# Four graph layers on one core: turns written out, another order ahead of them, and one maximum moved

## The chip, the cores and the metric

The kernel runs on one core of a Trainium2 chip. The metric is device time in microseconds (us), as the median over runs. Before the change it is 2304.39 us over three runs (2303.77 to 2307.83). The engines of the core are called PE (matmuls), PEld (its weight loads), DVE (vector), ACT (scalar), POOL (here it issues the gathers) and SP (it issues the other transfers).

## The reference

There are B = 8 batches of N = 1024 nodes with C = 128 features, and an adjacency matrix of N x N for each batch. Four layers follow each other, each with a normalization ahead of it and a sum behind it:

```
h = max(layernorm(x), 0); x = x + L0(adj, h)    # feature maxima over the first 25 neighbours, then a linear layer and relu
h = max(layernorm(x), 0); x = x + L1(h, adj)    # attention, one head, elu behind it
h = max(layernorm(x), 0); x = x + L2(h, adj)    # attention, four heads of 32 features
h = max(layernorm(x), 0); x = x + L3(h, adj)    # attention, one head

L0:  idx = the first 25 neighbours of each node;  agg = max over h[idx];  relu([h, agg] @ W + b)
L1:  e = where(adj > 0, leaky_relu(s1[i] + s2[j]), -9e15);  softmax over j;  times h W
```

## The kernel before

A batch is cut into T = 8 tiles of 128 nodes, and `turn(b)` carries one batch through the end of layer 0 and through the three attention layers. Beside them it prepares the next batch's layer 0: the adjacency tile is loaded (SP, `load_adj`), cast (ACT, `cast_mask`), turned (PE, `turn_mask`), kept (ACT, `keep_mask`), ranked (PE, `rank`, ACT, `keep_rank`), marked near (DVE, `mark_near`), coded (PE, `make_codes`) and listed (DVE, `list_sets`, which writes `index`). POOL then gathers by the list: in `gather` (L476) a tile takes 23 indirect transfers, 15 in the first batch. DVE takes the maximum of what came (`take_maximum`, L596 and L600). `gathered` has three slots, so the gathers of tile t wait for the maximum of tile t - 3. The neighbours past the 23rd (or 15th) come by matmuls with one-hot matrices: DVE's `pick` makes one (L632), PE's `unit` multiplies (L1312), DVE's `fold` takes the maximum (L645). The first batch has 20 such units, each later one four.

What is gathered is a table in DRAM. It is made for all eight batches ahead of the first turn, in a ring of two buffers: ACT normalizes (`norm_sets`, L1215), DVE builds maxima over sets of four nodes (`build_sets`, L612 and L615), SP stores (`store_table`, L390), and the next `norm_sets` in the same buffer waits for the store.

The order of the work is written by hand for each engine: a list of calls ahead of the turns, and in the turns small tables that say at which layer and which step i of its sums (`(layer, i)`) a piece for the next batch is done. `MAXIMA` is one of them: `{(1, 2): 0, (1, 7): 1, (2, 3): 2, (2, 7): 3, (2, 14): 4, (3, 1): 5, (3, 7): 6}`; tile 7's maximum stands in `turn` itself. `beside` carries them out. Each engine runs the turns 0 to 5 in a loop of its own (`Fori`), with the batch number in a register, from which the value of each wait on a semaphore is made; the turns 6 and 7 are written out behind it with numbers. `more` says that there is a next batch, `more2` that there is one behind it. DVE counts its own steps in `chain_done`, which `step.restart()` waits for and clears at the end of each turn in the loop.

A turn begins on DVE with L884 (the output of layer 0 for tiles 0 to 3), which waits for PE's L1344. The pieces that the prediction follows at the end of layer 1 are `list_sets`, the maximum at (1, 7), the last pair of sums (L824 on), `norm` (L526 to L519), ACT's normalization (L1046), PE's transposes (L1325) and PE's unit (L1312) ahead of them. In layer 2 `mark_edges` (L719) waits for ACT's `rough_edges` (L1107).

## Time and profile before

| | us |
|---|---|
| median of three runs | 2304.39 |
| the profiled execution | 2302.73 |
| its span, first to last instruction | 2301.0 |
| busy: PE, DVE, POOL, ACT | 1601.7, 1614.5, 1513.5, 1059.4 |
| chain that ended last, shares: PE, DVE, issue, ACT, POOL | 37%, 30%, 13%, 11%, 6% |

The span is cut best where something stands once in each turn. The last reduction of tile 7's maximum (L600) starts at 247.64, 514.23, 780.17, 1046.58, 1312.66, 1578.88, 1841.54 and 2094.26 us. In a line of the timeline the time in brackets is what the engine was idle ahead of the instruction, and the name behind the arrow is what came last before it started; "issue" means that the profile shows nothing that it waited for. The clock is that granted to PE as a share of 2.4 GHz.

### The profile page before, as it was taken

How to read it: one execution, taken by the hardware profiler on the slowest of the kernel's cores; microseconds unless marked ns; L12 is line 12 of the kernel's file. 1: busy time of each engine (PE TensorE's matmuls, PEld its weight loads, DVE VectorE, ACT ScalarE, POOL GpSimd, SP SyncE). 2: the span in 40 equal slices, each digit the busy share in tenths (PEclk: the TensorE clock that was granted, in tenths of full speed). 3: DMA queues.
4: the chain of work that ended last, by engine and by line, in shares of the span. 5: the costliest groups of instructions: out<-in, count | busy, mean ns of one | idle time of the engine just before them, and what ended most of it. 6: DMA issues, size and time to landing. Idle time of an engine off the chain costs nothing.

```text
span 2301.0 us, 51683 instructions
## 1 busy us (share of the span) xinstructions
PE 1601.7 (70%) x20012; PEld 1239.5 (54%) x20053; DVE 1614.5 (70%) x4038; ACT 1059.4 (46%) x2129; POOL 1513.5 (66%) x1422
## 2 busy tenths in 40 slices
PE   4787586775687666874867766875768757775676
PEld 2343364564475554663655654754546644754565
DVE  4675777766877677776777578766777767775564
ACT  3222537524555346444374345543374445543463
POOL 4765677767777677767777677776777677872000
PEclk7888778877888778886888877987788868876787
DMA  6344332333223332233322333233322342121000
GB/s 204 91 153 185 93 78 54 66 77 95 59 54 78 80 84 58 58 77 85 69 54 68 70 95 68 45 78 80 85 55 59 77 94 50 43 60 25 1 3 10
DMA packets 95008, 167.62 MB, mean 73 GB/s; under 512 B 26514, under 2 KB 59924, under 8 KB 92692
## 3 DMA queue, kind: packets, MB, share of 16 engines
q0 software_dynamic: 45056, 92.36, 19.1%
q1 hardware_dynamic: 49684, 71.65, 9.4%
q8 instruction: 172, 2.82, 0.5%
q14 instruction: 96, 0.79, 0.1%
HBM read 142.94 MB, written 20.97 MB: 71 GB/s over the span
## 4 chain that ended last, share of the span: by engine, by line
PE 37%; DVE 30%; issue 13%; ACT 11%; POOL 6%; DMA 2%; SPq 1%; DVEq 0%; ACTq 0%; POOLq 0%
PE ps_acc L1487 11%; POOL gathered L476 6%; ACT edges L1107 5%; PE ps_acc L1433 4%; PE ps_s L1285 4%; PE ps_acc L1312 4%; DVE edges L707 3%; PE ps_acc L1495 3%; PE ps_x L1397 3%; DVE part L783 2%; DVE gathered L596 2%; DVE edges L719 2%; ACT cols L1169 2%; PE ps_acc L1500 2%; PE ps_acc L1285 1%
## 5 line engine op out<-in xcount | busy, mean ns | idle before, releaser
L476 POOL DMA_INDIRECT gathered<-h_table,index x1408 | 1511.0, 1073 | 572.5 <-issue 448.5
L1487 PE MATMUL ps_acc<-part,edges 128*128 128x129 bf16 x6144 | 444.2, 236 | 189.1 <-DVE edges L710 189.1
L1487 PEld LDWEIGHTS ps_acc<-part,edges 128*128 128x128 bf16 x6144 | 403.3, 105 | 222.4 <-DVE edges L710 179.6
L1495 PE MATMUL ps_acc<-part,edges 128*128 128x66 bf16 x6144 | 308.9, 198 | 121.1 <-DVE edges L719 114.4
L1169 ACT ACTIVATE cols<-ps_acc,t_neg 128x33 f32<-128x33 f32 (+1 forms) x384 | 127.2, 337 | 548.1 <-PE ps_acc L1487 381.7
L1495 PEld LDWEIGHTS ps_acc<-part,edges 128*128 128x128 bf16 x6144 | 272.6, 101 | 139.5 <-DVE edges L719 84.4
L1500 PE MATMUL ps_acc<-npart,mask 128*128 128x66 bf16 x3072 | 273.4, 200 | 0.0
L1107 ACT ACTIVATE edges<-ps_x,s_steep 128x1024 bf16<-128x1024 f32 x224 | 235.9, 1119 | 61.6 <-PE ps_x L1397 58.2
L719 DVE TENSOR_TENSOR edges<-edges,mask 128x1024 bf16<-128x1024 bf16 x224 | 144.6, 689 | 59.7 <-ACT edges L1107 58.5
L1046 ACT ACTIVATE h<-xc,shift,rstd 128x128 f32<-128x128 f32 x192 | 79.0, 483 | 208.9 <-DVE shift L519 208.9
L1500 PEld LDWEIGHTS ps_acc<-npart,mask 128*128 128x128 bf16 x3072 | 170.5, 101 | 0.0
L1325 PE MATMUL ps_x<-ident,h 128*128 128x128 f32 x256 | 73.5, 352 | 128.3 <-ACT h L1046 124.4
L596 DVE TENSOR_TENSOR gathered<-gathered 128x768 f32<-128x768 f32 (+3 forms) x128 | 159.2, 1244 | 2.2
L824 DVE TENSOR_TENSOR cols<-cols 128x258 f32<-128x258 f32 (+1 forms) x128 | 46.1, 360 | 138.9 <-ACT cols L1169 126.5
L1107 ACT ACTIVATE edges<-ps_s,s_steep 128x1024 bf16<-128x1024 f32 x128 | 137.7, 1207 | 0.0
L1169 ACT ACTIVATE cols<-ps_acc,t_pos 128x33 f32<-128x33 f32 (+1 forms) x384 | 126.8, 337 | 0.0
L1312 PE MATMUL ps_s<-edges,h_part 128*128 128x512 bf16 x483 | 123.6, 418 | 4.3 <-issue 3.6
L1325 PEld LDWEIGHTS ps_x<-ident,h 128*128 128x128 f32 x256 | 37.9, 157 | 163.4 <-ACT h L1046 120.3
L1433 PE MATMUL ps_acc<-wr,hT 128*128 128x131 f32 (+1 forms) x384 | 112.6, 457 | 10.2 <-ACT wh L1128 9.6
L1285 PE MATMUL ps_s<-near,minus_one 128*128 128x256 bf16 x700 | 113.0, 296 | 5.2 <-ACT ranks L1080 5.1
L1063 ACT ACTIVATE near<-ps_mask 128x1024 bf16<-128x1024 bf16 x64 | 66.0, 1031 | 93.1 <-PE ps_mask L1273 93.1
L1433 PEld LDWEIGHTS ps_acc<-wr,hT 128*128 128x128 f32 x384 | 89.1, 311 | 28.7 <-ACT wh L1128 26.7
(163 smaller groups left out, 2721.3 us busy)
## 6 DMA issues: line engine op xcount, KB each, us to landing
adj_in<-in_adj_dram SPq DMA_DIRECT2D x64, 512.0 KB
gathered<-h_table,index POOLq DMA_INDIRECT x1408
h_table<-edges SPq DMA_DIRECT2D x16, 1024.0 KB, 5.0
edges<-in_x_dram SPq DMA_DIRECT2D x8, 512.0 KB, 5.1
x_next<-h_table SPq DMA_DIRECT2D x32, 128.0 KB
h<-h_table SPq DMA_DIRECT2D x32, 128.0 KB, 3.1
x_next<-in_x_dram SPq DMA_DIRECT2D x8, 512.0 KB
out_dram<-xc SPq DMA_DIRECT2D x16, 256.0 KB, 4.9
```

The lines of the kernel that those rows point to most:

```text
L476: nc.gpsimd.indirect_dma_start(out=gathered[:, t % SLOTS, k * C:(k + 1) * C], out_offset=None, in_=rows, in_offset=bass.IndirectOffsetOnAx ...
L596: step(nc.vector.tensor_tensor(rows[:, 0:pairs, :], rows[:, 0:pairs, :], rows[:, left - pairs:left, :], ALU.max))
L719: ins = nc.vector.tensor_tensor(edges[:, g, t, :], edges[:, g, t, :], mask[:, t, :], ALU.min)
L1107: nc.scalar.activation(edges[:, g, t, :], s1_row(k).rearrange("p a n -> p (a n)"), ACT.Relu, bias=s2_steep[:, at:at + 1], scale=STEEP).the ...
L1169: ins = nc.scalar.activation(halves[:, i % 4, s, g * D1:(g + 1) * D1], acc[:, g, s, :], ACT.Copy, scale=e[:, at:at + 1])
L1285: ins = nc.tensor.matmul(dst[:, r % 2, j % 2 * 2 * P:(j % 2 + 1) * 2 * P].rearrange("p (t n) -> p t n", t=2), minus_one[:, 0:1].to_broadca ...
L1312: ins = nc.tensor.matmul(unit_bank(b, u), h0_part[:, k, j, :], one_hot(b, half, u)[:, j, :], start=(j == k == 0), stop=(j == T - 1 and k = ...
L1325: ins = nc.tensor.transpose(ps_x[:, half, t % 4 * P:(t % 4 + 1) * P], src[:, t, :], ident[:, :])
L1433: nc.tensor.matmul(o, hT[:, t * P:(t + 1) * P], wr[layer][:, :], start=True, stop=True)\
L1487: ins = nc.tensor.matmul(acc[:, side * D1:(side + 1) * D1], edges[:, 2 * side, j, t * P:(t + 1) * P], part[:, k, at:at + D1], start=(j == ...
L1495: nc.tensor.matmul(acc[:, g * 2 * D1:(g + 1) * 2 * D1], edges[:, g0 + g, j, t * P:(t + 1) * P], part[:, k, at:at + 2 * D1], start=(j == g ...
L1500: ins = nc.tensor.matmul(acc_v[:, :, 1, :], mask[:, j, t * P:(t + 1) * P], npart[:, k, at:at + HG * D1].rearrange("p (h d) -> p h d", h=HG ...
```

## The change

Three things change. First, `Fori`, `restart` and the tests whether b is a number are gone: each engine runs `for b in range(B)`, so all eight turns are written out and each wait has a constant. Second, ahead of the turns the calls stand in another order on DVE, ACT, PE and SP: on DVE lists and maxima come earlier, on ACT the casts and ranks of tiles 6 and 7 come ahead of `norm_sets(1)`, and the last maximum and list no longer stand at the end. A memset of a part of `gathered` is gone. Third, in `MAXIMA` tile 1 goes from (1, 7) to (2, 0). The places left out below change the same test in the same way.

```diff
--- before.py
+++ after.py
@@ -35,12 +35,6 @@
     def settle(self, n=None):
         self.eng.wait_ge(self.sem, self.n if n is None else n)
-
-    def restart(self):
-
-        self.settle()
-        self.eng.sem_clear(self.sem)
-        self.n = 0
 def graph_layers(nc, x, adj, w0, b0, w1, a1, w2, b2, a2, w3, a3, out):
@@ -103,7 +97,7 @@
     NEAR = {(1, 4): (4, 5), (2, 9): (6, 7), (3, 5): (8, 9)}
     CODES = {(1, 5): 4, (2, 10): 6, (3, 6): 8}
     LISTS = {(1, 0): 3, (1, 6): 4, (2, -1): 5, (2, 11): 6, (3, -1): 7, (3, 6): 8}
-    MAXIMA = {(1, 2): 0, (1, 7): 1, (2, 3): 2, (2, 7): 3, (2, 14): 4, (3, 1): 5, (3, 7): 6}
+    MAXIMA = {(1, 2): 0, (2, 0): 1, (2, 3): 2, (2, 7): 3, (2, 14): 4, (3, 1): 5, (3, 7): 6}
     ONE_HOTS = {(1, 5): 0, (2, -1): 1, (2, 10): 2, (2, 12): 3}
     UNIT_MAXIMA = {(2, -1): 0, (3, 0): 3}
     HALF_NORMS = ((1, 6), (2, 13))
@@ -121,7 +115,7 @@
     def is_first(b):
-        return isinstance(b, int) and b == 0
+        return b == 0
     def units(b, n):
...
@@ -431,20 +425,17 @@
             load_adj(0, 7)
             load_x(0)
             load_adj(1, 0)
-            for b in (1, 2):
-                store_table(b)
             load_adj(1, 1)
-            for b in (3, 4, 5):
+            for b in (1, 2, 3, 4):
                 store_table(b)
             load_adj(1, 2)
-            store_table(6)
+            for b in (5, 6):
+                store_table(b)
             load_adj(1, 3)
             store_table(7)
             load_adj(1, 4)
-            with sp.Fori(0, B - 2) as b:
-                turn(b, True, True)
-            turn(B - 2, True, False)
-            turn(B - 1, False, False)
+            for b in range(B):
+                turn(b, b < B - 1, b < B - 2)
             for half in range(2):
                 sp.wait_ge(rows_stored[half], 16 + 16 * B)
...
@@ -955,8 +946,6 @@
                 for t in tiles:
                     mark_near(b, t)
-            last = (T - 1) % SLOTS
-            step(nc.vector.memset(gathered[:, last, FIRST_0 * C:FIRST * C], 0.0))
             stats_of(0)
             invert(meanvar_all[:, 0:1], rstd_all[:, 0:1], shift_all[:, 0:1])
             stats_of(1)
@@ -984,59 +973,55 @@
             take_maximum(0, 0)
             list_sets(0, 4)
             fold_pick(3)
+            list_sets(0, 5)
+            fold_pick(4)
+            take_maximum(0, 1)
             stats_of(5, 6)
-            fold_pick(4)
+            fold_pick(5)
             stats_of(7)
             invert(meanvar_all[:, 1:B], rstd_all[:, 1:B], shift_all[:, 1:B])
-            fold_pick(5)
-            take_maximum(0, 1)
-            list_sets(0, 5)
+            take_maximum(0, 2)
             near_tiles(0, 6, 7)
             fold_pick(6)
+            list_sets(0, 6)
+            fold_pick(7)
+            list_sets(0, 7)
+            fold_pick(8)
+            take_maximum(0, 3)
             build_sets(1)
-            fold_pick(7)
+            fold_pick(9)
+            bring_forward(0, 0)
             build_sets(2)
-            fold_pick(8)
-            take_maximum(0, 2)
-            list_sets(0, 6)
-            fold_pick(9)
+            fold_pick(10)
             build_sets(3)
-            for pair in (0, 1):
-                bring_forward(0, pair)
-            fold_pick(10)
-            take_maximum(0, 3)
-            list_sets(0, 7)
             fold_pick(11)
+            take_maximum(0, 4)
             build_sets(4)
             fold_pick(12)
+            bring_forward(0, 1)
             build_sets(5)
+            near_tiles(1, 0, 1)
             fold_pick(13)
-            take_maximum(0, 4)
+            next_rows()
+            list_sets(1, 0)
             fold_pick(14)
+            take_maximum(0, 5)
+            fold_pick(15)
             build_sets(6)
-            fold_pick(15)
-            next_rows()
-            near_tiles(1, 0, 1)
-            list_sets(1, 0)
             fold_pick(16)
-            take_maximum(0, 5)
+            build_sets(7)
             fold_pick(17)
-            build_sets(7)
+            take_maximum(0, 6)
+            list_sets(1, 1)
             for u in range(18, NU_0):
                 fold_pick(u)
             for pair in (2, 3):
                 bring_forward(0, pair)
             join(0, 0)
-            take_maximum(0, 6)
-            list_sets(1, 1)
             for b in (B - 2, B - 1):
                 dve.wait_ge(table_stored[b], STORES[b] * 16)
-            step.restart()
-            with dve.Fori(0, B - 2) as b:
-                turn(b, True, True)
-                step.restart()
-            turn(B - 2, True, False)
-            turn(B - 1, False, False)
+            for b in range(B):
+                turn(b, b < B - 1, b < B - 2)
         @block.scalar
         def _(act):
...
@@ -1236,37 +1221,35 @@
                 keep_mask(0, t)
                 cast_mask(0, t + 1)
             keep_ranks(0, 4)
-            norm_sets(1)
             for t in (6, 7):
                 keep_mask(0, t)
                 cast_mask((t + 1) // T, (t + 1) % T)
+            keep_ranks(0, 6)
+            norm_sets(1)
             norm_sets(2)
-            keep_ranks(0, 6)
+            for half in range(2):
+                keep_turned(0, 0, half, hT)
             norm_sets(3)
             norm_sets(4)
-            for half in range(2):
-                keep_turned(0, 0, half, hT)
-            norm_sets(5)
             keep_mask(1, 0)
             cast_mask(1, 1)
+            norm_sets(5)
+            keep_mask(1, 1)
+            keep_ranks(1, 0)
+            cast_mask(1, 2)
             norm_sets(6)
-            keep_mask(1, 1)
-            cast_mask(1, 2)
-            keep_ranks(1, 0)
             norm_sets(7)
             keep_mask(1, 2)
             cast_mask(1, 3)
-            with act.Fori(0, B - 2) as b:
-                turn(b, True, True)
-            turn(B - 2, True, False)
-            turn(B - 1, False, False)
+            for b in range(B):
+                turn(b, b < B - 1, b < B - 2)
         @block.tensor
         def _(pe):
             def turn_mask(b, t):
                 n = b * T + t
                 pe.wait_ge(adj_cast, n + 1)
-                if not (isinstance(b, int) and n == 0):
+                if not (n == 0):
                     pe.wait_ge(mask_kept, n)
                 for j in range(T):
...
@@ -1581,31 +1564,31 @@
             turn_mask(0, 7)
             units_0(5)
             rank_pair(0, 6, ps_s)
+            units_0(6)
             make_codes(0, 6)
-            units_0(6, 7, 8)
-            units_0(9)
+            units_0(7)
             make_codes(0, 7)
-            units_0(10, 11)
+            units_0(8, 9)
             turn_early(0, 0)
             turn_early(0, 1)
+            units_0(10)
+            turn_agg(0, 0)
+            units_0(11)
+            turn_mask(1, 0)
             units_0(12)
-            turn_agg(0, 0)
-            turn_mask(1, 0)
-            units_0(13)
             turn_mask(1, 1)
             rank_pair(1, 0, ps_s)
-            units_0(14, 15)
+            units_0(13)
             make_codes(1, 0)
-            units_0(*range(16, NU_0))
+            units_0(14, 15, 16)
+            make_codes(1, 1)
+            units_0(*range(17, NU_0))
             turn_mask(1, 2)
             pe.wait_ge(rank_kept, 2 * T + 4)
             sage_bias()
             sage_h(0)
-            make_codes(1, 1)
-            with pe.Fori(0, B - 2) as b:
-                turn(b, True, True)
-            turn(B - 2, True, False)
-            turn(B - 1, False, False)
+            for b in range(B):
+                turn(b, b < B - 1, b < B - 2)
 # ---- launch: one core; inputs and outputs as the reference has them ----
```

## Rows read from the trace of the kernel before

**Rows 1.** The page, part 1: busy time and instructions of each engine
```profile
PE 1601.7 (70%) x20012; PEld 1239.5 (54%) x20053; DVE 1614.5 (70%) x4038; ACT 1059.4 (46%) x2129; POOL 1513.5 (66%) x1422
```

**Rows 2.** Windows: stretch, length, busy us of PE, PEld, DVE, ACT, POOL, clock, DMA
```profile
247.64:1578.88 1331.24, 935.89 (x12267) 746.70 (x12285) 963.90 (x2380) 645.07 (x1291) 983.12 (x924) 0.81 0.31 71
1578.88:1841.54 262.66, 187.04 (x2455) 148.96 (x2457) 192.80 (x476) 129.03 (x259) 193.25 (x181) 0.81 0.31 71
```

**Rows 3.** Timeline of POOL: start, duration, engine, line, operation [idle before <- releaser]
```profile
921.38 0.94 POOL L476 DMA_INDIRECT gathered<-h_table,index  x1 [1.20 <-DVE agg L600]
...
1029.23 0.94 POOL L476 DMA_INDIRECT gathered<-h_table,index  x1 [12.38 <-DVE agg L600]
```

**Rows 4.** Timeline of DVE at a seam in the loop and at the last
```profile
1304.87 0.69 DVE L884 SCALAR_TENSOR_TENSOR xc<-ps_s,x_next 128x512 f32<-128x512 f32 x1 [3.07 <-issue]
...
1307.03 0.38 DVE L526 BATCH_NORM_AGGREGATE meanvar<-stats 128x2 f32<-128x6 f32 x4 [0.56 <-DVE stats L497]
...
1834.38 0.69 DVE L884 SCALAR_TENSOR_TENSOR xc<-ps_s,x_next 128x512 f32<-128x512 f32 x1
```

**Rows 5.** Windows, from tile 7's last reduction to tile 5's, three turns
```profile
780.17:999.14 218.97, 153.18 (x2007) 117.48 (x2009) 165.75 (x406) 114.35 (x229) 169.92 (x158) 0.79 0.30 70
1578.88:1800.51 221.63, 155.18 (x2015) 118.97 (x2017) 165.98 (x405) 114.54 (x229) 171.02 (x159) 0.79 0.30 70
1841.54:2060.68 219.14, 152.99 (x1998) 117.35 (x2001) 164.98 (x405) 110.14 (x224) 171.89 (x155) 0.79 0.28 62
```

**Rows 6.** Timeline of DVE and PE, the end of layer 1 in the third turn
```profile
858.62 2.61 DVE L596 TENSOR_TENSOR gathered<-gathered 128x1408 f32<-128x1408 f32 x2
...
862.64 0.42 DVE L824 TENSOR_TENSOR cols<-cols 128x258 f32<-128x258 f32 x1
...
869.45 0.16 DVE L519 SCALAR_TENSOR_TENSOR shift<-meanvar,rstd 128x4 f32<-128x4 f32 x1
...
859.57 7.44 PE L1312 MATMUL ps_s<-edges,h_part 128*128 128x512 bf16 x23 [0.34 <-issue]
870.20 1.63 PE L1325 MATMUL ps_x<-ident,h 128*128 128x128 f32 x4 [3.19 <-ACT h L1046]
```

**Rows 7.** Timeline of DVE, first edges of head 2 in layer 2, two turns
```profile
642.86 0.69 DVE L719 TENSOR_TENSOR edges<-edges,mask 128x1024 bf16<-128x1024 bf16 x1 [3.49 <-ACT edges L1107]
...
907.93 0.69 DVE L719 TENSOR_TENSOR edges<-edges,mask 128x1024 bf16<-128x1024 bf16 x1 [4.10 <-ACT edges L1107]
```

**Rows 8.** Timeline: a gather beside a maximum, and tile 7's maximum
```profile
859.30 1.75 POOL L476 DMA_INDIRECT gathered<-h_table,index  x1 [0.30 <-issue]
...
1043.93 2.62 DVE L596 TENSOR_TENSOR gathered<-gathered 128x1408 f32<-128x1408 f32 x2
```

**Rows 9.** PE's waits from 57.9 to 240.5: us in total, times, longest
```profile
PE ps_mask L1273 <- ACT adj_bf L1055: 12.5, 1, 12.5
PE ps_small L1299 <- DVE near L551: 6.9, 2, 4.4
PE ps_s L1285 <- ACT near L1063: 6.5, 1, 6.5
PE ps_small L1299 <- DVE index L574: 6.2, 2, 3.3
PE ps_s L1285 <- ACT ranks L1080: 3.4, 1, 3.4
```

**Rows 10.** Timeline of PE: a unit behind the wait for adj_bf, a unit in a row
```profile
110.00 6.77 PE L1312 MATMUL ps_acc<-cols,h_part 128*128 128x512 bf16 x23 [0.22 <-issue]
...
133.09 5.34 PE L1312 MATMUL ps_acc<-cols,h_part 128*128 128x512 bf16 x24
```

**Rows 11.** Timeline of ACT and DVE ahead of the first turn
```profile
103.65 0.49 ACT L1215 ACTIVATE edges<-edges,wh 128x128 f32<-128x128 f32 x1 [27.97 <-DVE wh L519]
...
145.31 3.19 ACT L1215 ACTIVATE edges<-edges,wh 128x128 f32<-128x128 f32 x8 [23.80 <-DMA h_table<-edges]
...
240.41 0.69 DVE L884 SCALAR_TENSOR_TENSOR xc<-ps_s,x_next 128x512 f32<-128x512 f32 x1 [0.31 <-issue]
```

More of the change, by code:

```diff
@@ L339, in load_adj @@
             def load_adj(b, t):
[L340 removed]
+                if not (b * T + t == 0):
                     sp.wait_ge(adj_cast, b * T + t)
@@ L1059, in keep_mask @@
                 act.wait_ge(mask_ps, n + 1)
-                if not (isinstance(b, int) and n < 2):
+                if not (n < 2):
                     act.wait_ge(codes_ps, n - 1)
@@ L1085, in part_high @@
                 act.wait_ge(part_loaded, (b + 1) * (16 * QUAD))
-                if not (isinstance(b, int) and b == 0):
-                    act.wait_ge(unit_ps, units(b - 1, NU) if not isinstance(b, int) or b > 1 else NU_0)
+                if not (b == 0):
+                    act.wait_ge(unit_ps, units(b - 1, NU) if b > 1 else NU_0)
                 nc.scalar.activation(h0_part[:, 0], x_next[:, :, :], ACT.Copy).then_inc(part_hi, 1)
@@ L1268, in turn_mask @@
                 pe.wait_ge(adj_cast, n + 1)
-                if not (isinstance(b, int) and n == 0):
+                if not (n == 0):
                     pe.wait_ge(mask_kept, n)
@@ L1279, in rank @@
                 pe.wait_ge(mask_kept, b * T + t + 2)
-                if not (isinstance(b, int) and 4 * pair + r < 2):
+                if not (4 * pair + r < 2):
                     pe.wait_ge(rank_kept, 4 * pair + r - 1)
@@ L1294, in make_codes @@
                 pe.wait_ge(near_ready, n + 1)
-                if not (isinstance(b, int) and n == 0):
+                if not (n == 0):
                     pe.wait_ge(index_ready, n)
```

11 lines of the change are left out of this document (5 added, 6 removed).

## The prediction

> **What bounds the kernel now.** I read the page first, for the share of each engine and the chain that ended last [rows 1]: PE has 70% of the span, DVE 70%, POOL 66%. No engine is full, so the time is a chain that changes engine. Then the windows, cut at the start of DVE's last reduction (L600) for tile 7 of each batch, which stands once in each turn [rows 2]: the first cut is at 247.64, five turns take 1331.24 us together (266.25 each) and the sixth 262.66, though all six do the same work. Then the timeline at each turn's seam, at the end of layer 1, and DVE's, POOL's and PE's waits ahead of the first turn.
>
> Two readings of the chain are left out. It runs through POOL from 237 to 410 us, but DVE never waits there for a gather: the gathers that L560 asks for had long landed, and one that happened to land last is named. And POOL waits for DVE itself [rows 3]: in one turn 1.20 us ahead of tile 5 and 12.38 us ahead of the next batch's first tile. So POOL follows. What sets a turn is DVE, ACT and PE handing tiles to each other.
>
> **1. The loop's back edge.** At a seam inside the loop DVE is idle for 3.07 us with "issue" ahead of L884, which is time that no other engine explains, and for 0.56 us more behind it [rows 4]. There are five such seams, one for each return to the loop's head, all within 0.1 us of this one. At the sixth, where the loop is left, the same L884 follows with no idle time noted. With the turns written out all should look like the sixth. By whole turns the price is 1331.24 - 5 x 262.66 = 17.9 us [rows 2], by the pauses 5 x 3.63 = 18.2. PE pauses at its own branch too, but in the sixth seam DVE's list_sets is what L884 comes behind, so PE's gain is covered. Taken: 17.9; bounds 15 (the first pause alone) and 18.5.
>
> **2. Waits on constants.** The stretch from the maximum of tile 7 to that of tile 5 takes 219.14 us in the seventh turn, which has constants already, 221.63 in the sixth and 218.97 in the third, both looped [rows 5]. A looped turn is as quick, so registers need not be the cause of 2.5 us. Taken: nothing; bounds 0 and 6 x 2.5 = 15 us of gain. Clearing the step semaphore goes too, and is inside part 1.
>
> **3. Tile 1's maximum out of (1, 7).** At the end of layer 1 DVE works without a pause: list_sets, the maximum from 858.62 on, the last pair at 862.64, the norm, whose last row ends at 869.61 [rows 6]. The moved piece is 862.64 - 858.62 = 4.02 us. Behind it ACT makes h and PE turns it at 870.20, having been idle 3.19 us: its unit (L1312) ended at 859.57 + 7.44 = 867.01 [rows 6]. So without the maximum the shift is ready at 865.6, PE's unit is last at 867.0, and PE gains 3.2 us at once. Its four transposes, paced by ACT's tiles now (1.63 us), find most tiles there and may give 0.5 more. I take 3.6 of the 4.02, with bounds 3.2 and 4.0.
>
> The price at (2, 0): DVE has done head 1's edges and waits for ACT's first of head 2, 3.49 us in the turn at 642.86 and 4.10 in the one at 907.93 [rows 7]. The maximum fits but for 0.5 us at worst, and behind it DVE waits again (it is not late for PE, whose sums of the second group are eight tiles off). So its cost is 0 to 0.5; without that cover it would be 4.0. Seven turns have it: 7 x 3.6 = 25.2 us; bounds 7 x 2.7 = 19 and 7 x 4.0 = 28.
>
> What is queued behind it: POOL's tile 4 needs this maximum (its slot is tile 1's). POOL comes to it earlier than DVE, so in the turn shown it would start at about 908.6 (907.9, and 0.7 us from a maximum's end to the gather). From tile 5's start at 921.38 to the end of tile 7 at 1029.23 - 12.38 = 1016.85, three tiles took 95.5 us [rows 3], so four take 127.3 and end at 1036, at 1038 with 2 us for the landing, an estimate. Tile 7's maximum starts at 1043.93 [rows 8], or at 1040.4 with part 1 gone. That is 2.4 us to spare, and some 4 more before PE wants it. A whole turn of POOL, eight tiles, takes 8 x 31.8 = 254.6 us at that rate, against a new turn of 262.66 - 3.6 = 259.1: it keeps up, with 4.5 to spare.
>
> Here the row speaks first: a gather issued beside the maximum took 1.75 us [rows 8], where most take 0.94, as in [rows 3]. The Trainium skill, SBUF — State Buffer, section Who interferes with whom, says that a tensor_tensor takes only the shared read side, and infers that descriptor generation needs the write side, so that it would not be held. The row differs and decides. By the row the new place is the better one, since POOL is waiting just then; by the rule it makes no difference; the sum is the same.
>
> **4. Ahead of the first turn.** PE's 20 units bound this stretch: the first starts at 57.91, the last ends at 231.3. PE's waits in it [rows 9]: 12.5 us for adj_bf, 6.9 for near from DVE (two), 6.5 for near from ACT, 6.2 for index (two), 3.4 for ranks: 35.5 us. Behind each it runs slowly: a unit takes 5.3 us in a row (x24) and 6.8 behind the wait for adj_bf (x23) [rows 10]. I followed the new order with the durations of DVE's timeline there: fold with pick 1.9 us, list_sets 3.5, a maximum 2.85, build_sets 3.5, a batch's stats 2.35, invert 3.3, two near 0.9, and four ranks on PE 4.4.
> - ACT sat 27.97 us in front of norm_sets(1), which waits for DVE's invert [rows 11]. Now the casts and tile 6's ranks come first: adj_bf of tile 7 is cast by 91.4 and the 12.5 us are gone.
> - list_sets(0, 5) is done by 93.6 and maximum 1 by 101, so POOL's tile 4 need not wait 11.9 us.
> - codes(0, 6) now waits for near behind stats, invert and maximum 2: PE ends unit 6 at 111.6, codes run at 116.6: 5.0 us, where it was 4.4. codes(0, 7) comes behind unit 7 with its list done: 3.3 gone.
> - mask(1, 1) wants adj_bf, cast behind norm_sets(4), which needs table 2 stored (store 1, issued at 138.5, let norm_sets(3) start at 145.31 [rows 11]: 6.8 us): PE is ready at 152.4, served at 157.2. Then keep_mask(1, 1) stands behind norm_sets(5): ranks start at 162.5. Together 9.5 us instead of 6.5; the 3.4 for ranks go, as they stand ahead of the next cast.
> - codes(1, 0) stand behind unit 13 and near is long there: 2.5 gone.
>
> Waits are then 2.9 + 5.0 + 9.5 = 17.4, 18.1 us less. Slow stretches number three, not six: some 6 us less. At the end DVE now has neither maximum 6 nor list (1, 1) between join and L884 at 240.41 [rows 11]; PE's sums ended at 236.9, so 3.6 less. In all 27 to 28 us; by the same order followed on DVE, the last fold falls at 207.4 and L884 at 213. Some wait in such a chain is always missed: I take 26, bounds 17 (the adj_bf wait with its slow unit, 14, and 3.6 at the end) and 30. All tables are stored by about 204, ahead of need. The memset of gathered (0.9 us at 2.05) was followed by 1.5 us of waiting for x: nothing.
>
> **The sum.** 17.9 + 25.2 + 26 = 69.1 us. The profiled execution took 2302.73 us (its span is 2301.0, 1.7 lies around it), so 2233.6; the median of the three runs, 2304.39, is 1.7 above, so **2235.3**.
>
> **Rivals.**
> - *POOL becomes late (10%).* If POOL's four tiles take over 5 us more than reckoned, tile 7's maximum and join wait, and part 3 is given back: 2235 + 25 = 2260. For: 2.4 us to spare. Against: 4.5 us a turn are free, and this first slip is not carried on.
> - *The start stays bound by the tables (10%).* The ring store, norm_sets, build_sets has two slots, and mask (1, 1) now stands behind two of its steps. If the stores slip by some 9 us as they meet gathers that start earlier, part 4 gives 17: 2244; with a second slip 2252.
> - *Constants do save (8%)*: part 2's 15 us: 2220.
> - *Straight code is fetched too late (3%), slower than before.* The looped body could be the cheaper one to deliver, and eight written turns could show pauses like that of 3.63 us. It takes 69.1 / 3.63 = 19 of them on DVE, three a turn in turns 1 to 7, before the gain is gone; with four a turn, 28 in all, it is 2235 + 102 = 2337. Against: turn seven has straight code now and no idle time above its like. The Trainium skill, Runtime: NRT & Kernel Launch, section Instruction fetch mechanics, says a long stream is fetched ahead in order and mostly hidden; by it this rival falls away, and nothing in the sum changes.
> - *The start's gain is hidden (1%)*: the first turn waits for something that did not move, and 2261 is left. Against: its gathers come some 30 us earlier, and nothing else in it is loaded late.
>
> **Chances and range.** My forecast 68%, the rivals 10, 10, 8, 3 and 1%. Its own range, from the bounds 15 + 19 + 17 = 51 and 18.5 + 28 + 30 = 76.5, is 2228 to 2253. With 8 in 10 asked, and constants and POOL's rival partly in: 2222 to 2256. A measurement of this kernel tells 0.2% (4.6 us) from no change: faster by more than that 96%, within 1%, slower 3%.
>
> **What would show it.** Part 1: no "issue" ahead of L884 and turns 2 to 6 as long as the sixth but for part 3. Part 3: L824 right behind list_sets at the end of layer 1, PE's transposes there 3 to 4 us earlier, DVE's idle time at (2, 0) gone, and POOL waiting for DVE at tile 4. Part 4: the first L884 at 213 to 216, not 240.41, and no PE wait for adj_bf of 12.5. It is wrong if turns stay above 262, if DVE waits for gathers, or if the first L884 is later than 224.

## The result, and the profile after

The changed kernel takes 2218.02 us, the median of four runs (2216.77 to 2219.82), against 2306.11 us for four runs of the kernel before beside it: a ratio of 0.9619 [0.9602, 0.9635]. I had forecast 2235.3 and a range of 2222 to 2256. The sign was right; the time is 17 us below the forecast and 4 us below the range. The profiled execution took 2216.77 us, its span is 2214.7, so 86.3 us of span are gone where I had summed 69.1.

The page of the changed kernel, part 1, the first line of part 4, and one line of part 5 (busy us and mean ns of one; behind the last bar the idle time ahead of it):

```profile
PE 1562.4 (71%) x20011; PEld 1218.8 (55%) x20053; DVE 1606.8 (73%) x4037; ACT 1055.7 (48%) x2129; POOL 1537.7 (69%) x1422
...
PE 31%; DVE 28%; POOL 18%; issue 11%; ACT 9%; DMA 2%; SPq 1%; DVEq 0%; POOLq 0%; ACTq 0%
...
L587 DVE TENSOR_TENSOR gathered<-gathered 128x1408 f32<-128x1408 f32 (+3 forms) x128 | 158.3, 1237 | 29.1 <-DMA gathered<-h_table,index 26.9
```

Beside [rows 1], PE is busy for 39.3 us less (1601.7 to 1562.4) with the same instructions. Work that did not change got shorter, and that is half of this document. POOL is busy for 24.2 us more with the same 1422 instructions, and has 18% of the chain. And DVE now waits for gathers, 26.9 us in all, which it never did before.

Lines have moved: L884 is L875, L600 is L591, L596 is L587, L476 is L467, L824 is L815, L1325 is L1308, L1433 is L1416, L1397 is L1380, L719 is L710, L1312 is L1295. Each turn is cut where its first L875 (before: L884) starts:

| us | start | turn 1 | 2 | 3 | 4 | 5 | 6 | 7 | last | span |
|---|---|---|---|---|---|---|---|---|---|---|
| before | 240.4 | 266.0 | 265.9 | 266.4 | 266.2 | 266.2 | 263.3 | 252.7 | 213.9 | 2301.0 |
| after | 209.0 | 254.4 | 255.3 | 256.7 | 256.0 | 256.0 | 256.0 | 247.6 | 223.9 | 2214.7 |

The start is 31.4 us shorter (forecast 26), the seven turns 64.8 (forecast 43.1), and the last turn, for which I forecast nothing, is 10.0 longer.

Windows of the changed kernel: PE's 20 units ahead of the turns, the third turn, turn seven and the last (columns as in [rows 2]):

```profile
57.90:209.00 151.10, 133.14 (x738) 69.77 (x750) 123.28 (x266) 43.42 (x84) 120.72 (x100) 0.93 0.50 172
...
718.64:975.30 256.66, 183.78 (x2453) 147.06 (x2457) 191.65 (x477) 128.38 (x258) 199.68 (x187) 0.81 0.31 74
1743.27:1990.84 247.57, 177.33 (x2369) 141.21 (x2373) 184.54 (x454) 117.60 (x245) 193.01 (x177) 0.81 0.28 62
1990.84:2214.70 223.86, 130.15 (x2037) 110.01 (x2037) 122.81 (x352) 101.73 (x222) 9.82 (x11) 0.75 0.04 8
```

Turn seven is 9 us shorter than the third, since it prepares less, and this matters below. The last turn should hold next to no POOL work (0.37 us before); 9.82 us of gathers stand in it.

The timeline of the changed kernel (idle time ahead in brackets): a seam, the end of layer 1 on DVE and PE, tile 7's maximum in turn three, and the same in the last turn:

```profile
463.31 0.68 DVE L875 SCALAR_TENSOR_TENSOR xc<-ps_s,x_next 128x512 f32<-128x512 f32 x1
...
803.57 0.24 DVE L565 TENSOR_SCALAR index<-top,first_row 128x24 uint32<-128x24 f32 x1
803.72 0.42 DVE L815 TENSOR_TENSOR cols<-cols 128x258 f32<-128x258 f32 x1
810.49 0.16 DVE L510 SCALAR_TENSOR_TENSOR shift<-meanvar,rstd 128x4 f32<-128x4 f32 x1
...
804.55 7.46 PE L1295 MATMUL ps_s<-edges,h_part 128*128 128x512 bf16 x23 [0.22 <-issue]
811.85 0.87 PE L1308 MATMUL ps_x<-ident,h 128*128 128x128 f32 x4
815.99 1.88 PE L1380 MATMUL ps_x<-hT,wr 128*128 128x512 f32 x4
...
727.99 2.62 DVE L587 TENSOR_TENSOR gathered<-gathered 128x1408 f32<-128x1408 f32 x2 [4.70 <-DMA gathered<-h_table,index]
...
2006.68 2.62 DVE L587 TENSOR_TENSOR gathered<-gathered 128x1408 f32<-128x1408 f32 x2 [11.02 <-DMA gathered<-h_table,index]
2010.83 1.12 PE L1322 MATMUL ps_x<-ident,agg 128*128 128x128 f32 x4 [12.96 <-DVE agg L591]
```

Four things stand here. At the seam the 3.07 us of "issue" of [rows 4] are gone. At the end of layer 1 the last pair of sums stands right behind list_sets, where [rows 6] had 4.02 us of maximum. Behind it PE's transposes follow the unit with no pause, where there was one of 3.19 us, and take 0.87 us instead of 1.63 [rows 6]. And tile 7's maximum waits for its gathers: 4.70 us in turn three, 11.02 in the last, where PE waits 12.96 behind it.

### The profile page after: what moved, and what is told of

Its sections match the earlier page's. It is cut to its first block, busy times and chain, and to the rows that moved or that the text cites. A ratio compares the mean times of both kernels' runs of the same rounds, so it can differ in the third digit from the quotient of the medians.

```text
span 2214.7 us, 49247 instructions
## 1 busy us (share of the span) xinstructions
PE 1562.4 (71%) x20011; PEld 1218.8 (55%) x20053; DVE 1606.8 (73%) x4037; ACT 1055.7 (48%) x2129; POOL 1537.7 (69%) x1422
## 4 chain that ended last, share of the span: by engine, by line
PE 31%; DVE 28%; POOL 18%; issue 11%; ACT 9%; DMA 2%; SPq 1%; DVEq 0%; POOLq 0%; ACTq 0%
POOL gathered L467 18%; PE ps_acc L1470 8%; ACT edges L1092 4%; PE ps_acc L1295 3%; PE ps_s L1268 3%; PE ps_acc L1416 3%; DVE edges L698 3%; DVE edges L701 3%; PE ps_acc L1478 3%; PE ps_x L1380 2%; DVE edges L710 2%; DVE part L774 2%; DVE gathered L587 1%; PE ps_s L1295 1%; DVE edges L712 1%
## 5 line engine op out<-in xcount | busy, mean ns | idle before, releaser
L467 POOL DMA_INDIRECT gathered<-h_table,index x1408 | 1535.2, 1090 | 464.6 <-issue 426.4
L1154 ACT ACTIVATE cols<-ps_acc,t_neg 128x33 f32<-128x33 f32 (+1 forms) x384 | 127.3, 338 | 554.2 <-PE ps_acc L1470 380.5
L587 DVE TENSOR_TENSOR gathered<-gathered 128x1408 f32<-128x1408 f32 (+3 forms) x128 | 158.3, 1237 | 29.1 <-DMA gathered<-h_table,index 26.9
L710 DVE TENSOR_TENSOR edges<-edges,mask 128x1024 bf16<-128x1024 bf16 x224 | 143.8, 688 | 32.4 <-ACT edges L1092 31.1
L815 DVE TENSOR_TENSOR cols<-cols 128x258 f32<-128x258 f32 (+1 forms) x128 | 45.9, 359 | 141.6 <-ACT cols L1154 125.7
L1308 PE MATMUL ps_x<-ident,h 128*128 128x128 f32 x256 | 65.4, 326 | 105.7 <-ACT h L1031 103.1
L1295 PE MATMUL ps_s<-edges,h_part 128*128 128x512 bf16 x483 | 124.1, 420 | 3.1 <-issue 2.7
L1308 PEld LDWEIGHTS ps_x<-ident,h 128*128 128x128 f32 x256 | 34.9, 147 | 134.5 <-issue 110.0
L1416 PE MATMUL ps_acc<-wr,hT 128*128 128x131 f32 (+1 forms) x384 | 98.2, 401 | 10.7 <-ACT wh L1113 9.2
L1268 PE MATMUL ps_s<-near,before 128*128 128x256 bf16 x200 | 59.6, 302 | 50.8 <-issue 44.0
## 6 DMA issues: line engine op xcount, KB each, us to landing
out_dram<-xc SPq DMA_DIRECT2D x16, 256.0 KB, 2.9
```

The lines of the kernel that those rows point to most:

```text
L467: nc.gpsimd.indirect_dma_start(out=gathered[:, t % SLOTS, k * C:(k + 1) * C], out_offset=None, in_=rows, in_offset=bass.IndirectOffsetOnAx ...
L587: step(nc.vector.tensor_tensor(rows[:, 0:pairs, :], rows[:, 0:pairs, :], rows[:, left - pairs:left, :], ALU.max))
L710: ins = nc.vector.tensor_tensor(edges[:, g, t, :], edges[:, g, t, :], mask[:, t, :], ALU.min)
L1154: ins = nc.scalar.activation(halves[:, i % 4, s, g * D1:(g + 1) * D1], acc[:, g, s, :], ACT.Copy, scale=e[:, at:at + 1])
L1268: ins = nc.tensor.matmul(dst[:, r % 2, j % 2 * 2 * P:(j % 2 + 1) * 2 * P].rearrange("p (t n) -> p t n", t=2), minus_one[:, 0:1].to_broadca ...
L1295: ins = nc.tensor.matmul(unit_bank(b, u), h0_part[:, k, j, :], one_hot(b, half, u)[:, j, :], start=(j == k == 0), stop=(j == T - 1 and k = ...
```

## The experiments

Each kernel was timed against the kernel before on the same chip; the ratios' intervals are 95%. Spans and turns are those of the profiled execution. The number of a line can be off by a few from one kernel to the next.

### The move alone

```diff
 # in the kernel before
-    MAXIMA = {(1, 2): 0, (1, 7): 1, (2, 3): 2, ...
+    MAXIMA = {(1, 2): 0, (2, 0): 1, (2, 3): 2, ...
```

> The kernel before with one edit: tile 1's maximum at (2, 0) in place of (1, 7). Theory A (the moved maximum is worth 5.4 us in each of seven turns, since PE's clock stays at its upper level behind it, and the last turn loses about 10 us because tile 7's gathers are late behind the later gate): 38 - 10 = 28 us less, about 2278. Theory B (only the 3.6 us that I summed, no late gathers): 25 us less, turns 3.6 us shorter and no wait for gathers in the last one. The trace tells them apart: from the first of layer 1's heads to layer 2's, 5.4 us shorter by A and 3.6 by B; the wait for gathers in the last turn is 8 to 11 us by A and 0 by B.

Measured: 2272.55 against 2299.68 us, 0.9871 [0.9855, 0.9887]. The seven turns add up to 1804.9 instead of 1846.7 us, so 41.8 less or 6.0 each, where I had 25.2; the last turn is 14.0 us longer. From layer 1's first head (DVE's row that writes `top_s`) to layer 2's it takes 70.5 us in the mean over the seven turns, against 75.9 before: 5.4 us less, as theory A had it. The timeline of this kernel, DVE ahead of the last turn's maximum:

```profile
2061.45 2.62 DVE L596 TENSOR_TENSOR gathered<-gathered 128x1408 f32<-128x1408 f32 x2 [13.41 <-DMA gathered<-h_table,index]
```

The wait is longer than the 8 to 11 us of theory A. So the loop and the start have no part in either surprise: the move alone gains more a turn than I said, and the move alone makes POOL late at the end.

### The written-out turns alone

```diff
 # in the kernel before, on each of the four engines
-            with dve.Fori(0, B - 2) as b:
-                turn(b, True, True)
-                step.restart()
-            turn(B - 2, True, False)
-            turn(B - 1, False, False)
+            for b in range(B):
+                turn(b, b < B - 1, b < B - 2)
```

> The kernel before with all turns written out and nothing else moved. Theory A (back edges 18 us, and the constants or the missing branch also take some 9 us out of the turns' insides): 27 us less, about 2279. Theory B (back edges alone): 18 us less, about 2288, and the looped turns' insides stay as they were.

Measured: 2281.93 against 2299.68 us, 17.8 less, 0.9918 [0.9904, 0.9932]. The turns are 259.6, 262.7, 262.8, 262.8, 263.0, 264.1 and 251.4 us, 20.3 less together. POOL's gathers were written out in the kernel before already, so four engines changed. A seam of this kernel, with no idle time:

```profile
1026.23 0.68 DVE L882 SCALAR_TENSOR_TENSOR xc<-ps_s,x_next 128x512 f32<-128x512 f32 x1
```

The turns come down to the sixth's length before (263.3) and no further, but for the first. That is the back edge at about its forecast 17.9, and constants at nothing: had they been worth 2.5 us a turn, some 260.8 would stand there.

### The start alone

```diff
 # the kernel before, with the new order of calls ahead of the turns (DVE and SP, and
 # likewise ACT and PE); Fori, restart and MAXIMA as before
             list_sets(0, 4)
             fold_pick(3)
+            list_sets(0, 5)
+            fold_pick(4)
+            take_maximum(0, 1)
...
```

> The kernel before with only the new order ahead of the turns, loops kept. Theory A: the first L884 at 209 and 31 us less, about 2275, since at 266 us a turn POOL has time to spare and nothing gives the gain back. Theory B (what the start gains is partly given back in the first turn): under 26 us less.

Measured: 2270.60 against 2299.68 us, 0.9882 [0.9864, 0.9899]. The first L884 stands at 209.4 instead of 240.4 us, 31.0 less, and the turns behind it are as before (2.8 us less in sum). The whole 31 us belong to the start, and nothing of them is given back.

### The change with the one maximum put back

```diff
 # in the changed kernel
-    MAXIMA = {(1, 2): 0, (2, 0): 1, (2, 3): 2, ...
+    MAXIMA = {(1, 2): 0, (1, 7): 1, (2, 3): 2, ...
```

> The changed kernel with tile 1's maximum put back to (1, 7). Theory A: each turn 5.4 us longer, the 11 us wait for tile 7's gathers in the last turn gone: 38 - 10 = 28 us more than the changed kernel, about 2246. Theory B (POOL's sum of work is the bound from end to end, so turns may grow into its waits): under 15 us more.

Measured: 2252.99 against 2299.68 us, 0.9794 [0.9778, 0.9809]; the span is 36.2 us longer than the changed kernel's, where theory A had 28. The turns are 44.7 us longer than the changed kernel's (6.4 each) and the last is 9.7 shorter, 214.2. Here the two kernels differ in one number, so their traces can be laid beside each other. The third turn of this kernel, windows and timeline of PE:

```profile
732.88:995.63 262.75, 187.53 (x2453) 150.06 (x2457) 191.80 (x477) 128.91 (x258) 197.24 (x185) 0.80 0.30 71
...
819.24 7.51 PE L1295 MATMUL ps_s<-edges,h_part 128*128 128x512 bf16 x23 [0.22 <-issue]
830.04 1.54 PE L1308 MATMUL ps_x<-ident,h 128*128 128x128 f32 x4 [3.29 <-ACT h L1031]
836.02 2.72 PE L1380 MATMUL ps_x<-hT,wr 128*128 128x512 f32 x4
```

Against the changed kernel's rows above: this turn is 6.09 us longer with the same 2453 matmuls. 3.75 of it are PE's own busy time (187.53 against 183.78) and 2.34 its idle time. From the unit's end to the end of the first four products (836.02 + 2.72 against 815.99 + 1.88) it takes 11.99 us here (from 826.75) and 5.86 there (from 812.01): 3.3 us of pause, 1.84 more from the first transpose to the product (5.98 against 4.14), 0.84 more for the four products themselves; with 0.16 us of overlap between unit and transposes that is the whole. So the maximum's pause is only half of what it cost.

### The changed kernel once more

> The changed kernel itself, on the same chip as the next three, so that they can be compared with it. Both theories: 88 us less than before, about 2212 to 2218.

Measured: 2218.26 against 2302.05 us, 0.9639 [0.9623, 0.9655], 83.8 us less (expected 88), with the last turn at 223.9 and 10.99 us of waiting for gathers in it. Both readings repeat. The waits for gathers in turns 2 to 7 do not: they are 0.8 to 1.8 us here and 1.7 to 4.7 in the first profile, and each turn is as long within 0.1 us all the same.

### The same maximum at a third place

```diff
 # in the changed kernel
-    MAXIMA = {(1, 2): 0, (2, 0): 1, (2, 3): 2, ...
+    MAXIMA = {(1, 2): 0, (1, 3): 1, (2, 3): 2, ...
```

> The changed kernel with tile 1's maximum at (1, 3), where DVE waits 3.7 us for ACT, instead of (2, 0). Tile 4's gathers then never wait for it. Theory A (the last turn's 11 us are lost because POOL is held at this gate to the pace of the turns, 1.2 us a turn and 5.8 in the first, and takes 130 us for the four tiles behind it): the wait in the last turn nearly vanishes, layer 1 costs DVE 0.3 us a turn more, in sum 6 to 10 us less than the changed kernel. Theory B (POOL has no time to gain, its sum alone decides): no change, within 2 us.

Measured: 2213.71 us (2213.20 to 2221.86) against 2302.05, 0.9621 [0.9604, 0.9637]; the profiled run is the slowest of the five. Two rows of DVE's timeline in it:

```profile
1558.48 1.63 DVE L587 TENSOR_TENSOR gathered<-gathered 128x1408 f32<-128x1408 f32 x1 [2.45 <-DMA gathered<-h_table,index]
...
2010.48 2.62 DVE L587 TENSOR_TENSOR gathered<-gathered 128x1408 f32<-128x1408 f32 x2 [3.61 <-DMA gathered<-h_table,index]
```

With its slot free earlier POOL waits for DVE for only 2.7 us in all, and the last turn waits 3.6 us instead of 11.0 and takes 217.7. The price is the first row: tile 1's own gathers may now be late, and that turn took 261.4. By the median it is the best complete version here, 4.5 us under the changed kernel beside it (theory A had 6 to 10), but the two intervals overlap.

### Fewer gathers, first in the last batch, then in all

```diff
 # in the changed kernel; 8 of batch 7's gathers are left out (in the second kernel 56 of batches 1 to 7)
+    def count(b, t):
+        return FIRST_0 if b == 0 else FIRST - 2 if b == B - 1 and t >= 4 else FIRST
...
-                for k in range(FIRST_0 if b == 0 else FIRST):
+                for k in range(count(b, t)):
```

> The changed kernel with 21 gathers instead of 23 for tiles 4 to 7 of the last batch alone; it leaves out two neighbours of these four tiles, 8 gathers. Theory A (the last turn waits for POOL): 8 x 1.39 = 11 us earlier at POOL, the wait of 11.0 us in the last turn gone, about 10 us less than the changed kernel. Theory B (something else is late in the last turn): no change.

> The same two gathers left out for tiles 4 to 7 of batches 1 to 7; it leaves out 56 gathers. Theory A (in turns 1 to 6 the waits of 1.7 to 4.7 us for tile 7's gathers are covered): those waits vanish too, but the time is that of the run with the last batch alone, within 2 us. Theory B (they set the turns' length): some 2 us a turn more, 10 to 15 us below that run.

Measured: 2209.00 us, 0.9608 [0.9588, 0.9627], for the last batch alone; 2208.87, 0.9595 [0.9579, 0.9611], for all. The first brings the last turn from 223.9 to 213.6 us, its old length, with 0.7 us of waiting left. The second takes away DVE's waits in turns 2 to 7 as well, and gains nothing more: its turns are 254.3, 255.3, 256.6, 256.0, 256.0, 256.0 and 247.6, each within 0.1 us of the changed kernel's. (The start of both, which the edits do not touch, is 2.5 and 3.0 us longer in the profiled execution, so a start is not to be read closer than that.) What covers them shows on PE and DVE of the second kernel at the seam of turn three:

```profile
726.16 2.62 DVE L589 TENSOR_TENSOR gathered<-gathered 128x1408 f32<-128x1408 f32 x2
735.04 0.69 DVE L647 TENSOR_TENSOR aggT<-aggT,ps_x 128x512 f32<-128x512 f32 x1 [4.76 <-PE ps_x L1324]
...
732.35 1.60 PE L1270 MATMUL ps_acc<-near,minus_one 128*128 128x256 bf16 x7
...
733.89 0.60 PE L1310 MATMUL ps_x<-ident,h 128*128 128x128 f32 x4
```

DVE's maximum no longer waits, and DVE then waits 4.76 us for PE, which has the next batch's ranks ahead of the transposes. In the last turn there is no next batch, so no ranks stand there and the wait counts in full. This run also answers whether POOL bounds the turns. In the changed kernel POOL's round and the turn are both 256.0 us, which looks like a bound; with 8 gathers less a turn POOL waits for DVE for 98.7 us in sum instead of 12.2, and the turn is still 256.0.

### Twelve matmuls more

```diff
 # in the kernel before: the unit at the end of layer 1 first runs 12 of its matmuls once more
-                            unit(b + 1, NP - 2)
+                            unit(b + 1, NP - 2, 4)
```

> The kernel before, with twelve more matmuls ahead of the 24 of the unit at the end of layer 1 (the first half of the unit done once more, into the same bank, and overwritten), so that PE is busy where it sat idle for 3.2 us ahead of the transposes; the maximum stays at (1, 7). Theory A (part 3 gained 5.6 us and not 3.6 between the heads of layers 1 and 2, because without the idle time PE keeps its upper clock for the transposes and the f32 products behind them): from layer 1's head to layer 2's 1.2 to 1.7 us shorter in each of seven turns, the four transposes in 0.8 us instead of 1.6, 8 to 12 us less in all, though work was added. Theory B (the clock has no part in it, more work is only more work): no gain, or up to 2.6 us a turn more.

Measured: 2295.71 (11 runs) against 2304.27 us (22 runs), 0.9966 [0.9951, 0.9981]: more work, and 8.6 us faster. PE at the end of layer 1 in this kernel's first turn:

```profile
325.45 5.20 PE L1312 MATMUL ps_s<-edges,h_part 128*128 128x512 bf16 x12
330.48 5.34 PE L1316 MATMUL ps_s<-edges,h_part 128*128 128x512 bf16 x24
336.40 1.48 PE L1329 MATMUL ps_x<-ident,h 128*128 128x128 f32 x4 [0.57 <-ACT h L1046]
...
341.09 1.88 PE L1401 MATMUL ps_x<-hT,wr 128*128 128x512 f32 x4
```

The added matmuls fill the pause, of which 0.57 us are left. DVE's maximum is still where it was, so h comes no earlier, and the transposes still follow ACT's tiles (1.48 us; I had expected 0.8). The kernel before at the same place of its first turn:

```profile
337.60 1.63 PE L1325 MATMUL ps_x<-ident,h 128*128 128x128 f32 x4 [3.13 <-ACT h L1046]
...
343.66 2.76 PE L1397 MATMUL ps_x<-hT,wr 128*128 128x512 f32 x4
```

From the transposes' start to the end of the first four products it takes 6.57 us with the added matmuls and 8.82 without; over the seven turns it is 6.55 to 6.57 and 7.34 to 8.82. The windows of the two stretches, first with the added matmuls, then without (columns as in [rows 2]):

```profile
336.40:343.00 6.60, 5.89 (x25) 3.69 (x26) 5.98 (x13) 3.63 (x12) 5.33 (x5) 1.00 0.19 51
...
337.60:346.42 8.82, 8.65 (x25) 5.84 (x26) 6.24 (x14) 3.93 (x12) 7.20 (x6) 0.61 0.15 46
```

The same 25 matmuls ran at a granted clock of 1.00 and at 0.61. So it is shown that the pause ahead of these small f32 matmuls slows them, and by the clock. The transposes are paced by ACT in both kernels, so ACT is not what changed.

From layer 1's first head to layer 2's the mean over the turns falls from 75.93 to 74.88 us, 1.05 us where theory A had 1.2 to 1.7. The seven turns together are only 3.6 us shorter in the profiled execution (1843.1 against 1846.7); the 8.6 us are those of the medians, at the low end of the 8 to 12. The Trainium skill, TensorE: Matmul & The Clock Gate, section HAM oscillation — how this bites in real kernels, advises for matmuls with few rows to restructure the loop so that PE stays warm, or to pad the rows. The padding here is of another kind, whole matmuls put into a pause, and the granted clocks of 1.00 and 0.61 agree with the aim.

### Two pieces of the start by themselves

```diff
 # act_only: in the kernel before, ACT
-            norm_sets(1)
             for t in (6, 7):
                 keep_mask(0, t)
                 cast_mask((t + 1) // T, (t + 1) % T)
+            keep_ranks(0, 6)
+            norm_sets(1)
             norm_sets(2)
-            keep_ranks(0, 6)
```

> The kernel before with ACT's order alone changed ahead of the turns: the casts and ranks of tiles 6 and 7 ahead of norm_sets(1). Theory A (the step that I summed at 14.1 us, of which codes(0, 6) takes back 2.2, since DVE's order is still the old one): the wait of 12.5 us for adj_bf gone, the first L884 about 12 us earlier, at 228, and 12 us less. Theory B (only DVE's new order makes room): under 6 us.

```diff
 # end_only: in the kernel before, DVE (and make_codes(1, 1) on PE likewise earlier)
             build_sets(7)
+            take_maximum(0, 6)
+            list_sets(1, 1)
             for u in range(18, NU_0):
                 fold_pick(u)
             for pair in (2, 3):
                 bring_forward(0, pair)
             join(0, 0)
-            take_maximum(0, 6)
-            list_sets(1, 1)
```

> The kernel before with only the last maximum and the list of tile 1 ahead of units 18 and 19 on DVE, and its codes behind unit 16 on PE. Theory A (DVE is the last ahead of L884): the first L884 some 3 us earlier, at 237.5, where I summed 3.6. Theory B (folds 18 and 19 are now late instead): no earlier than 240.

Measured: the first 2284.48 against 2304.27 us, 0.9917 [0.9899, 0.9934], its first L884 at 221.4, so 19.0 us earlier (expected 12); the second 2300.37, 0.9983 [0.9972, 0.9994], at 237.8, so 2.6 earlier (expected 2.9). The waits of PE in act_only from 57.9 on (total, times, longest), its window, and behind it the window of the kernel before:

```profile
PE ps_small L1299 <- DVE near L551: 8.5, 2, 6.0
PE ps_s L1285 <- ACT near L1063: 7.3, 1, 7.3
PE ps_small L1299 <- DVE index L574: 6.2, 2, 3.3
PE ps_s L1285 <- ACT ranks L1080: 3.5, 1, 3.5
...
57.90:221.38 163.48, 134.49 (x759) 70.26 (x756) 124.02 (x267) 45.75 (x86) 117.57 (x100) 0.92 0.46 159
...
57.90:240.50 182.60, 142.70 (x739) 72.63 (x750) 122.86 (x266) 45.08 (x86) 114.08 (x101) 0.86 0.41 143
```

The wait for adj_bf of [rows 9] is gone, the ones for near are 2.4 us longer, and PE's idle time in the stretch falls by 10.9 us. The other 8.2 are PE's busy time: the window 57.90 to 240.50 of the kernel before has 142.70 us at a granted clock of 0.86, this one 134.49 at 0.92, for the same calls (the counts x739 and x759 differ because some matmuls are missing from a trace). This one reordering gives back 8.2 us by the clock beside 10.9 by the waits.

### Two turns in each round of the loop

```diff
 # in the kernel before, DVE; SP, ACT and PE likewise (they have no restart)
-            with dve.Fori(0, B - 2) as b:
-                turn(b, True, True)
+            with dve.Fori(0, (B - 2) // 2) as i:
+                turn(i * 2, True, True)
+                step.restart()
+                turn(i * 2 + 1, True, True)
                 step.restart()
```

> The kernel before with two turns written in the loop's body and three rounds of it: two returns to the head instead of five, each wait still made from a register. Theory A (each return costs 3.3 to 3.6 us and a register's wait nothing): 3 x 3.5 = 10.5 us less, and the odd turns, whose seam has no return, are 262.7 long. Theory B (the registers carry the cost): under 4 us less, and all turns 266 long.

Measured: 2288.50 against 2304.27 us, 0.9935 [0.9913, 0.9956]. The seams of this kernel on DVE, two with a return to the loop's head (761.77 and 1287.29) between two without:

```profile
495.60 0.69 DVE L885 SCALAR_TENSOR_TENSOR xc<-ps_s,x_next 128x512 f32<-128x512 f32 x1
...
761.77 0.69 DVE L885 SCALAR_TENSOR_TENSOR xc<-ps_s,x_next 128x512 f32<-128x512 f32 x1 [3.12 <-issue]
...
1024.68 0.69 DVE L885 SCALAR_TENSOR_TENSOR xc<-ps_s,x_next 128x512 f32<-128x512 f32 x1
...
1287.29 0.69 DVE L885 SCALAR_TENSOR_TENSOR xc<-ps_s,x_next 128x512 f32<-128x512 f32 x1 [3.24 <-issue]
```

The pause goes with the return and not with registers: every seam here forms its waits from a register and clears the semaphore, and only the two with a return pause. The turns add up to 1833.7 us, 13.0 less than before, where three returns fewer should give 10.5. The lengths of single turns do not sort as neatly (266.2, 262.9, 262.6, 266.6, 262.9 for turns 2 to 6), and the start is 4.8 us shorter, which I can't explain. The Trainium skill, Runtime: NRT & Kernel Launch, section Instruction fetch mechanics, says that a taken branch to a target outside the pages at hand must wait until that page is fetched; the 3.12 and 3.24 us at the returns alone agree, but no run here shows that the fetch is what takes them.

## Why the prediction was off, step by step

**The frame held, but for the last turn.** A chain across DVE, ACT and PE sets the first seven turns, and POOL follows. Even at a POOL round as long as the turn this is so, by the run with fewer gathers in all batches. In the last turn POOL's gathers hold the chain.

**Part 1, the back edge: right.** Forecast 17.9, bounds 15 to 18.5; alone the written-out turns gave 17.8 us by the medians and by the spans. By the turns only they gave 20.3, above the bound; in that run the start and the last turn are 0.7 and 1.9 us longer.

**Part 2, constants: right,** at nothing. The rival at 2220 falls, though the measured time lies near it: it would have needed turns of 260.8 in the run with written-out turns alone.

**Part 3, the maximum: mechanism right, its term mis-sized.** The step that failed is "PE gains 3.2 us at once", with 0.5 more from the transposes, 3.6 taken "of the 4.02" and "7 x 4.0 = 28" as the upper bound. Measured are 6.4 us a turn, 44.7 in seven. I took the piece that leaves DVE's chain for the most that could be gained. But PE's pause was also what PE ran slowly behind. The transposes and products behind it, in two windows of the kernel before and one of the changed kernel:

```profile
870.20:871.83 1.63, 1.52 (x5) 0.89 (x6) 1.53 (x5) 1.10 (x3) 1.27 (x2) 0.77 0.15 40
871.83:876.00 4.17, 4.03 (x17) 3.18 (x17) 3.12 (x7) 2.59 (x9) 3.26 (x4) 0.68 0.18 49
...
811.00:818.00 7.00, 6.21 (x30) 3.91 (x29) 6.12 (x15) 3.87 (x13) 5.48 (x6) 1.00 0.26 50
```

The granted clock was 0.77 and 0.68 there and is 1.00 now. The levels of 1.2 and 2.4 GHz are 0.5 and 1.0, so before the change PE ran on both behind its pause of 3.19 us, and now with no pause it is on the upper one. In the fourth turn the two kernels that differ only here are 5.6 us apart from layer 1's first head to layer 2's, 1.0 ahead of it, 0.4 at the turn's end and -0.2 in between; the 5.6 are explained above, for the 1.4 I know no instruction. The step at (2, 0) held: DVE's idle time there is gone and layer 2 is 0.2 us longer, inside the 0 to 0.5.

**Part 3, what is queued behind it: wrong in the last turn.** I wrote of tile 7 "2.4 us to spare, and some 4 more before PE wants it", and gave POOL's lateness 10%. Three terms of that step missed. From the gate (tile 4's first gather) it had 131.8 us until DVE asks for tile 7 (908.6 to 1040.4), 127.3 for the four tiles and 2 for the landing. In turn seven DVE asks after 122.8 us (2006.68 - 11.02 - 1872.91), the four tiles take 130.8 and the last gather is used 3.0 us behind its issue: 130.8 + 3.0 - 122.8 = 11.0 us of waiting. The largest miss is the 9.0 us of the first term: I followed a middle turn only, and turn seven is 9 us shorter than it, so its successor asks for tile 7 earliest. The last turn also lacks the ranks that hide the wait elsewhere. From the gate of the third turn the three are 130.6, 129.0 and 4.6 us, and DVE waits 3.05; there the landing, "an estimate" of 2, missed most. So turns 2 to 7 wait 1.7 to 4.7 us at no cost, and the last waits 11.0 and pays 10. "If DVE waits for gathers" was one of my signs of being wrong, and it showed. The rival's mechanism came true, and cost time in one turn of eight; its price, "part 3 is given back", did not.

The gate, the slow tile and the last gather of tile 7, POOL's timeline in the changed kernel from turn seven on, with DVE's row beside the longest gather:

```profile
1872.91 1.27 POOL L467 DMA_INDIRECT gathered<-h_table,index  x1 [1.22 <-DVE agg L591]
...
1880.34 2.23 POOL L467 DMA_INDIRECT gathered<-h_table,index  x1 [0.31 <-issue]
...
1885.38 4.09 POOL L467 DMA_INDIRECT gathered<-h_table,index  x1 [0.30 <-issue]
...
1885.36 3.09 DVE L710 TENSOR_TENSOR edges<-edges,mask 128x1024 bf16<-128x1024 bf16 x5
...
2002.76 0.95 POOL L467 DMA_INDIRECT gathered<-h_table,index  x1 [0.30 <-issue]
```

Tile 4 now meets the maxima of tiles 2 and 3 and runs of L710 in its 23 gathers and takes 37.8 us here (37.5 in the third turn). In the kernel before it was tile 5 that stood beside them, and it took 35.1 us (921.38 to 956.5), which is in the mean of 31.8 that I used. So the slow tile explains little: the four tiles missed by 1.7 us in the third turn and 3.5 in turn seven.

**Part 4, the start: waits right, slow stretches mis-sized.** PE's waits in the changed kernel from 57.9 to 209:

```profile
PE ps_mask L1256 <- ACT adj_bf L1040: 5.3, 1, 5.3
PE ps_small L1282 <- DVE near L542: 5.2, 1, 5.2
PE ps_s L1268 <- ACT near L1048: 3.7, 1, 3.7
PE ps_small L1282 <- DVE index L565: 2.9, 1, 2.9
```

They come to 17.1 us where I had 17.4, and each is the one I named (2.9, then 5.0 as 5.2, then 9.5 as 5.3 + 3.7 = 9.0). In the window PE's idle time is 151.10 - 133.14 = 17.96 us against 39.90 before, 21.9 less, where I had 18.1 for waits and 3.6 for the end (2.6 in the run with the end alone): 21.7. The failing term is "slow stretches number three, not six: some 6 us less": PE's busy time fell by 142.70 - 133.14 = 9.6. The granted clock rose from 0.86 to 0.93 in the same windows, and busy time times clock is nearly the same (122.7 and 123.8), so the clock accounts for it. The other 1.7 us I took off myself with the words "some wait in such a chain is always missed"; none was. 21.7 + 6 - 1.7 = 26, and 21.9 + 9.6 = 31.5 measured, above the bound of 30, which had no room for the clock.

**The sum.** By the parts of the span, each with the run that isolates it: 20 (turns written out) + 45 (maximum) + 31 (start) - 10 (last turn) = 86, against 17.9 + 25.2 + 26 + 0. Two of the three misses have one root: what a pause ahead of PE costs in the slow stretch behind it was left out in part 3 and counted too small in part 4. The third, of the other sign, hid part of the first two in the total; that the time still came near the range is owed to that. The three pieces are not quite independent: each made alone, they take 29.9 (move), 17.8 and 33.8 us off the span, 81.5 together and not 86.3, and the largest part of the gap is that the move alone pays 14.0 us in the last turn and gains 41.8 in the seven others, where it pays 9.7 and gains 44.7 with the rest; why is open. Of the rivals the tables (2244) did not hold the start, the start's gain was not hidden, and straight code was not fetched late: no seam of the changed kernel shows "issue" ahead of L875.

## What to carry to other kernels

Price a removed pause ahead of PE as the pause plus the slow stretch behind it: compare the same matmuls, and the granted clock, behind a pause and in a row, and don't take the removed instruction's length as the upper bound. When an engine with its own queue has little to spare, follow it through the shortest turn and the last one, not through a middle turn, because what covers its lateness there may be missing. And that an engine is never idle and its round is as long as the turn does not make it the bound: take a little of its work away and look.

## What the runs showed of the hardware that I had not expected

Adding 12 matmuls of 128x512 a turn made a kernel 8.6 us faster (2295.71 against 2304.27 us), by leaving PE less idle ahead of small f32 matmuls, whose granted clock is 1.00 and not 0.61 in the first turn.

A return to the head of the loop cost about 3.1 us of idle time ahead of DVE's first instruction, at every return and at no other seam, however the waits' values were formed.

Issuing a gather on POOL took 0.94 us mostly, 2.23 at 1880.34 beside a maximum on f32, and 4.09 at 1885.38 beside five bf16 multiplies of 3.09 us. In the kernel before, the 244 gathers with no DVE instruction beside them took 0.94 to 1.10 us each, so every longer one stood beside one. The Trainium skill, SBUF — State Buffer, section Who interferes with whom, infers that a tensor_tensor does not hold descriptor generation; both rows speak against that, and the measurement decides. They show it by the overlap in time alone; what exactly is shared was not tried.
